# A recurrent expert layer computed in blocks of rows sorted by expert, in one core of an audio tower

## What was changed

Stage 6 loses its separate router and its loop over the experts. In its place:

- The router runs inside the stage. It ranks the tokens of each step by expert and gives each (token, choice) a row number in one of the step's regions. Region f of step t holds the sequences that last started in step f. A token goes to the region of an earlier step if the same expert was the same choice there, else to region t.
- Each region has 19 blocks of 128 rows, one expert to a block, padded. Step t computes its regions 0 to t, which makes 190 blocks in all.
- GpSimd scatters the rows of `z` to DRAM (48 indirect DMAs). Blocks are loaded from there in chunks of four, transposed, computed, and stored to DRAM. GpSimd gathers the results (48 indirect DMAs), and VectorE mixes the two choices.
- Each block loads its own weights: Wi and Wh for an older region (8 x 128 columns), Wi alone for region f = t. Wo for all experts is loaded during the layer norm, as is a second copy of Wh.
- All matmuls are f32 now. Each gate of an older region takes two matmuls of 128 columns, and of region f = t one.
- Rows of `xs` that no token writes must be zero, so stage 3 stores 20 pieces of 128 x 1216 zeros.

```diff
+            @block.gpsimd
+            def _(pool):
+                nc.gpsimd.memset(zeros[:], 0.0).then_inc(zeros_ready, 1)
+
+            @block.sync
+            def _(sp):
+                sp.wait_ge(zeros_ready, 1)
+                pieces = 0
+                for dram in cleared:
+                    flat = dram.rearrange("(p r) d -> p (r d)", p=P)
+                    for at_col in range(0, flat.shape[1], ZERO_COLS):
+                        sp.dma_start(flat[:, at_col:at_col + ZERO_COLS], zeros[:]).then_inc(stored, 16)
+                        pieces += 1
+                sp.wait_ge(stored, pieces * 16)
...
+def stage3(nc, io, K, scratch):
+    scratch["lstm_xs"] = [nc.dram_tensor(f"lstm_xs{t}", ((t + 1) * R_ROWS, P), F32, kind="Internal").ap() for t in range(STEPS)]
+    dense_attention(nc, io, K, "attn1", "attn1_b", float(P) ** -0.5, 1, P, cleared=scratch["lstm_xs"])
...
+R_TILES = 2 * TILES
+R_BLOCKS = (R_TILES * P + E2 * (P - 1)) // P
+R_ROWS = R_BLOCKS * P
+R_CHUNK = 4
+R_VALUES = 9
+R_WEIGHTS = 4
+WI_AT = (0, 3, 1, 2)
...
+def region_chunks():
+
+    out, m = [], 0
+    for t in range(STEPS):
+        for f in range(t + 1):
+            for j in range(0, R_BLOCKS, R_CHUNK):
+                width = min(R_CHUNK, R_BLOCKS - j)
+                out.append((t, f, j, width, m))
+                m += width
     return out
...
+        CHUNKS_R = region_chunks()
+        N = len(CHUNKS_R)
+        BLOCKS = [(n, t, f, j0 + i, i) for n, (t, f, j0, width, _) in enumerate(CHUNKS_R) for i in range(width)]
+        M = len(BLOCKS)
+        first_chunk = [min(n for n, c in enumerate(CHUNKS_R) if c[0] == t) for t in range(S)] + [N]
+        GATES_AT = [(0, 2, 3) if t == 0 else (0, 1, 2, 3) for _, t, _, _, _ in BLOCKS]
+        first_gate = [sum(len(v) for v in GATES_AT[:m]) for m in range(M + 1)]
+        GROUPS_R = []
+        for n, (t, f, j0, width, m0) in enumerate(CHUNKS_R):
+            for i in range(0, R_CHUNK, 2):
+                GROUPS_R.append((n, t, f, j0 + i, min(2, width - i), m0 + i))
+        group_at = {(t, f, j0 + i): q for q, (_, t, f, j0, width, _) in enumerate(GROUPS_R) for i in range(width)}
+        mix_at = {first_chunk[t + 1] + 5: t for t in range(S - 1)}
+        USES = []
+        for n in range(N):
+            USES.append(("x", n, 0))
+            if n - 2 in mix_at:
+                USES += [("y", mix_at[n - 2], half) for half in range(2)]
+        USES += [("y", S - 1, half) for half in range(2)]
...
+            def load(n):
+                t = CHUNKS_R[n][0]
+                if n == first_chunk[t]:
+                    sp.wait_ge(scattered[t], R_TILES * 16)
+                if n >= 4:
+                    sp.wait_ge(tr_full, use_at["x", n - 4, 0] + 1)
+                sp.dma_start(x[n % 4][:, 0:CHUNKS_R[n][3], :], rows(xs, n)).then_inc(x_in[n % 4], 16)
+
+            def store(n):
+                sp.wait_ge(yo_ready, n + 1)
+                sp.dma_start(rows(ys, n), yo[n % 3][:, 0:CHUNKS_R[n][3], :]).then_inc(ys_out[n % 3], 16)
+
+            def load_weights(m):
+                n, t, f, j, i = BLOCKS[m]
+                if m >= R_WEIGHTS:
+                    sp.wait_ge(g_full, m - R_WEIGHTS + 1)
+                c = f * R_BLOCKS + j
+                e = sp.value_load(table[0:1, c:c + 1], min_val=0, max_val=E - 1)
+                width = 8 * P if f < t else 4 * P if t > 0 else 3 * P
+                sp.dma_start(w[m % R_WEIGHTS][:, 0:width],
+                             lstm_w[bass.ds(e, 1), :, 0:width].squeeze(0)).then_inc(w_in[m % R_WEIGHTS], 16)
+
+            sp.wait_ge(table_ready, 1)
+            for m in range(R_WEIGHTS):
+                load_weights(m)
+            for n in range(4):
+                load(n)
...
+        @block.gpsimd
+        def _(pool):
+            for s in range(S):
+                pool.wait_ge(z_tok_ready, ((s + 1) * TILES + 3) // 4)
+                pool.wait_ge(pos_ready, s + 1)
+                for t in range(TILES):
+                    for k in range(2):
+                        c = (s * TILES + t) * 2 + k
+                        pool.indirect_dma_start(xs[s], bass.IndirectOffsetOnAxis(ap=pos[:, c:c + 1], axis=0),
+                                                z_tok[:, s * TILES + t, :], None).then_inc(scattered[s], 16)
+            for s in range(S):
+                pool.wait_ge(scattered[s], R_TILES * 16)
+            pool.wait_ge(bo_full, NCH)
+            for s in range(S):
+                stored(pool, first_chunk[s + 1])
+                if s >= 2:
+                    pool.wait_ge(mixed, (s - 1) * TILES)
+                for t in range(TILES):
+                    for k in range(2):
+                        c = (s * TILES + t) * 2 + k
+                        pool.indirect_dma_start(yt[:, s % 2, t, k, :], None, ys[s],
+                                                bass.IndirectOffsetOnAxis(ap=pos[:, c:c + 1], axis=0)).then_inc(gathered[t // 2], 16)
+                for i in range(3):
+                    pool.wait_ge(gathered[i], 4 * 16 * (s + 1))
...
+            def turn(n):
+                u = use_at["x", n, 0]
+                pe.wait_ge(x_in[n % 4], 16 * (n // 4 + 1))
+                if u >= 2:
+                    pe.wait_ge(tr_free, u - 1)
+                for i in range(CHUNKS_R[n][3]):
+                    mm = nc.tensor.transpose(tr[u % 2][:, i * P:(i + 1) * P], x[n % 4][:, i, :], K["ident"][:])
+                mm.then_inc(tr_full, 1)
...
+            def gates(m):
+                n, t, f, j, i = BLOCKS[m]
+                pe.wait_ge(w_in[m % R_WEIGHTS], 16 * (m // R_WEIGHTS + 1))
+                wm = w[m % R_WEIGHTS]
+                if i == 0:
+                    pe.wait_ge(tr_free, use_at["x", n, 0] + 1)
+                if m >= 4:
+                    pe.wait_ge(g_read, first_gate[m - 3])
+                if f < t:
+                    pe.wait_ge(h_done, group_at[t - 1, f, j] + 1)
+                bank = g_ps[m % 4]
+                for q in GATES_AT[m]:
+                    at_q = slice(q * P, (q + 1) * P)
+                    mm = nc.tensor.matmul(bank[:, at_q], wm[:, WI_AT[q] * P:(WI_AT[q] + 1) * P],
+                                          xT[n % 3][:, i * P:(i + 1) * P], start=True, stop=(f == t))
+                    if f < t:
+                        mm = nc.tensor.matmul(bank[:, at_q], wm[:, (4 + q) * P:(5 + q) * P],
+                                              kept(state, f, j, 1), start=False, stop=True)
+                mm.then_inc(g_full, 1)
+
+            def output(m, e):
+                n, t, f, j, i = BLOCKS[m]
+                pe.wait_ge(h_done, group_at[t, f, j] + 1)
+                if i == 0 and n >= 2:
+                    pe.wait_ge(yo_ready, n - 1)
+                nc.tensor.matmul(o_ps[n % 2][:, i * P:(i + 1) * P], kept(state, f, j, 1),
+                                 wo[:, bass.ds(e, 1), :].squeeze(1), start=True, stop=True).then_inc(o_full, 1)
...
+            turn(0)
+            turn(1)
+            expert = {}
+            for m in range(M + R_CHUNK):
+                if m < M:
+                    n, t, f, j, i = BLOCKS[m]
+                    c = f * R_BLOCKS + j
+                    expert[m] = pe.value_load(table[0:1, c:c + 1], min_val=0, max_val=E - 1)
+                    gates(m)
+                    if i == 0 and n + 2 < N:
+                        turn(n + 2)
+                    if i == 1 and n in mix_at:
+                        for half in range(2):
+                            turn_back(mix_at[n], half)
+                if m >= R_CHUNK:
+                    output(m - R_CHUNK, expert.pop(m - R_CHUNK))
+            for half in range(2):
+                turn_back(S - 1, half)
...
+            def gates(q):
+                n, t, f, j0, width, m0 = GROUPS_R[q]
+                if q >= 3:
+                    act.wait_ge(h_done, q - 2)
+                for i in range(width):
+                    m, j = m0 + i, j0 + i
+                    act.wait_ge(g_full, m + 1)
+                    if j == 0 and f == t:
+                        act.wait_ge(bv_ready, f + 1)
+                    for v in GATES_AT[m]:
+                        at_v = v if f == t else 4 + v
+                        nc.scalar.activation(gate[q % 3][:, v, i * P:(i + 1) * P], g_ps[m % 4][:, v * P:(v + 1) * P],
+                                             ACT.Tanh if v == 2 else ACT.Sigmoid,
+                                             bias=bv[:, f, j, at_v:at_v + 1]).then_inc(g_read, 1)
+
+            def squash(q):
+                n, t, f, j0, width, m0 = GROUPS_R[q]
+                act.wait_ge(c_ready, q + 1)
+                if q >= 2:
+                    act.wait_ge(h_done, q - 1)
+                nc.scalar.activation(tc[q % 2][:, 0:width * P], kept(cell, f, j0, width), ACT.Tanh).then_inc(tc_ready, 1)
+
+            for q in range(len(GROUPS_R) + 1):
+                if q < len(GROUPS_R):
+                    gates(q)
+                if q >= 1:
+                    squash(q - 1)
...
```

(218 more changed lines are left out.)

457 lines of the change are left out of this document (204 added, 253 removed).

## The computation

```python
def step(carry, xt):
    h, c = carry
    gates = xt @ Wi + h @ Wh + b
    i_, f_, g_, o_ = jnp.split(gates, 4, axis=-1)
    c = jax.nn.sigmoid(f_) * c + jax.nn.sigmoid(i_) * jnp.tanh(g_)
    h = jax.nn.sigmoid(o_) * jnp.tanh(c)
    return ((h, c), h @ Wo + bo)
...
logits = flat_x @ router_w + router_b
top_vals, top_idx = jax.lax.top_k(logits, K)
rw = jax.nn.softmax(top_vals, axis=1)
mask = (top_idx.T[:, None, :] == jnp.arange(E)[None, :, None]).astype(x.dtype)
expert_x = (mask[..., None] * flat_x[None, None]).reshape(K, E, S_, B_, I_)
out = run_ke(expert_x, Wi, Wh, b, Wo, bo)
out = out.reshape(K, E, N, -1)
y = jnp.einsum('ken,nk,keno->no', mask, rw, out)
```

## Baseline

| | |
|---|---|
| time before, median of 3 | 2889.21 us (2884.63 to 2900.66) |
| the profiled execution's own time | 2890.33 us |
| its span in the profile | 2888.5 us |
| busy PE (matmul) / PEld (weight load) | 2460.7 us (85%) / 1756.3 us (61%) |
| busy DVE (VectorE) / ACT (ScalarE) | 1736.0 us (60%) / 1331.0 us (46%) |
| busy POOL (GpSimd) | 349.4 us (12%) |
| mean granted TensorE clock | 0.91 |
| DMA | 288.82 MB, mean 100 GB/s |

### Profiler output for the unedited kernel

How to read it: one execution, slowest core, us unless ns; L and a number is a source line. 1 busy time by engine, 2 the same in 40 slices (tenths; PEclk the granted TensorE clock), 3 DMA queues, 4 the chain that set the end, 5 groups by cost and what they waited for, 6 DMA issues and landing times. The chain is left out here.

```text
span 2888.5 us, 48283 instructions
## 1 busy us (share of the span) xinstructions
PE 2460.7 (85%) x16558; PEld 1756.3 (61%) x16606; DVE 1736.0 (60%) x3614; ACT 1331.0 (46%) x2809; POOL 349.4 (12%) x368
## 2 busy tenths in 40 slices
PE   7289999987799987978959999997799999973995
PEld 4145555555788875744736777775566666642883
DVE  3278888863426325522548888886677776743224
ACT  2267777762124314455514555553355555531441
POOL 0000000000420330000002333232000000003233
PEclk8579999997899998989959999998899999985996
DMA  3366666642326300010030232120433223202671
GB/s 116 118 183 193 193 192 189 194 150 115 106 81 201 115 25 3 1 44 17 1 145 24 80 119 119 80 80 23 109 80 71 66 67 79 52 3 72 206 232 58
DMA packets 169014, 288.82 MB, mean 100 GB/s; under 512 B 45386, under 2 KB 127682, under 8 KB 165010
## 3 DMA queue, kind: packets, MB, share of 16 engines
q1 hardware_dynamic: 154482, 262.73, 29.4%
q0 software_dynamic: 6144, 12.60, 1.4%
q10 hardware_dynamic: 8224, 11.36, 1.3%
HBM read 168.77 MB, written 80.65 MB: 86 GB/s over the span
## 5 line engine op out<-in xcount | busy, mean ns | idle before, releaser
L3302 ACT ACTIVATE lstm_gate<-lstm_g_ps,lstm_bias 128x373 f32<-128x373 f32 x368 | 204.2, 574 | 189.0 <-PE lstm_g_ps L3262 170.5
L3880 DVE TENSOR_REDUCE caus_nmx<-caus_a_ps 128x4 f32<-128x512 f32 (+5 forms) x352 | 215.9, 642 | 107.4 <-PE caus_a_ps L3691 104.7
L3262 PE MATMUL lstm_g_ps<-lstm_state,lstm_w 128*128 128x373 f32 x640 | 257.3, 483 | 7.5 <-DVE lstm_state L3401 4.2
L3828 ACT ACTIVATE caus_probsT<-caus_s_ps 128x512 f32<-128x512 f32 (+4 forms) x352 | 189.6, 559 | 150.5 <-PE caus_s_ps L3710 147.0
L471 PE MATMUL lstm_g_ps<-lstm_xm,lstm_wi 128*128 128x374 f32 x768 | 248.6, 432 | 0.0
L3330 POOL TENSOR_TENSOR lstm_xm<-lstm_z_part,lstm_row 128x374 fp32r<-128x374 f32 x128 | 144.4, 1152 | 779.9 <-DVE lstm_z_part L463 468.3
L3691 PE MATMUL caus_a_ps<-caus_ks,caus_qs 96*128 96x128 f32 (+6 forms) x768 | 180.5, 327 | 10.5 <-DVE caus_nmx L3880 10.4
L3710 PE MATMUL caus_s_ps<-caus_qs,caus_ks 98*128 98x128 f32 (+6 forms) x768 | 186.4, 333 | 0.5 <-ACT caus_probsT L3828 0.4
L1076 DVE TENSOR_REDUCE rel_nmax<-rel_s_ps 128x1 f32<-128x746 f32 x192 | 178.8, 931 | 7.7 <-PE rel_s_ps L914 0.8
L471 PEld LDWEIGHTS lstm_g_ps<-lstm_xm,lstm_wi 128*128 128x128 f32 x768 | 142.4, 191 | 64.9 <-issue 2.6
L929 PE MATMUL rel_t_ps<-tower_ident,rel_probs 128*128 128x128 f32 x1152 | 169.2, 284 | 12.7 <-DVE rel_probs L1056 8.1
(11 more groups left out here) (465 smaller groups left out, 5143.0 us busy)
## 6 DMA issues: line engine op xcount, KB each, us to landing
lstm_row<-gates SPq DMA_DIRECT2D x16, 1536.0 KB, 13.0
moe_w<-in_moe_w SPq DMA_DIRECT2D x38, 578.0 KB, 3.8
moe_ew<-in_moe_w SPq DMA_DIRECT2D x33, 578.0 KB, 3.8
caus_qs<-caus_xh SPq DMA_DIRECT2D x128, 93.2 KB, 2.2
caus_ks<-caus_xh SPq DMA_DIRECT2D x120, 93.2 KB, 2.1
lstm_row<-gates SPq DMA_DIRECT2D x8, 1152.0 KB, 7.3
moe_x<-moe_xs SPq DMA_DIRECT2D x71, 128.0 KB, 3.7
moe_ys<-moe_yo SPq DMA_DIRECT2D x71, 128.0 KB, 1.7
```

Of the source, the lines that this page charges most:

```text
L3262: mm = nc.tensor.matmul(bank, w[e % 2][:, 4 * P + g * P:4 * P + (g + 1) * P], state[e % 2][k or 0][i][:], start=False, stop=True)
L3302: nc.scalar.activation(gate[x % 3][g][:], g_ps[n % RING][:, 0:HALF], ACT.Tanh if g == 2 else ACT.Sigmoid, bias=b[:, e, g:g + 1]).then_inc( ...
L3828: nc.scalar.activation(probsT[j][0:rows, heads[0]:heads[-1] + 1, q0 - j * P:q1 - j * P], heads_of(s_ps[at % 3][0:rows, :], heads, q1 - q0) ...
L3880: nc.vector.tensor_reduce(nmx[0:rows, slot, heads[0]:heads[-1] + 1, t:t + 1], heads_of(bank[0:rows, :], heads, k1 - k0), AX.X, ALU.max, ne ...
```

## Measured

Run time went up by 3.1%.

The changed kernel takes 2982.62 us (median of 9 runs, 2973.77 to 2993.86) against 2890.56 us for the kernel before (10 runs). The ratio is 1.0313, 95% interval 1.0292 to 1.0334: slower by 92 us. The forecast was slower too, but at 2916 us, by 27 us. Its range, 2840 to 2990 us, holds the time, and the size of the effect is off by more than a factor of three.

A forecast was written before the change was run, and what follows sets the result against it. TensorE bounded the old 480 us loop; the order of waits was to bound the new one at 472 us. 472 - 480 + 17 + 18 = +27 us gave 2916 us, 8 times in 10 between 2840 and 2990.

The forecast's parts named there:

- TensorE's work falls: Recurrent loop: f32 matmuls of 128 columns at 0.24 us, plus outputs and transposes, bring TensorE work to some 350 us.
- The order of waits takes the gain back: Recurrent loop: TensorE issues block m-4's output before block m+1's gates, and its late state takes back the saved work.
- The chain of 5.4 us a pair of blocks, 472 us for the loop: Older regions: 3.2 us from gates to state plus 2.2 us; 308 us for 57 pairs, 472 us with the rest.
- would go the other way: Recurrent loop: a lower clock in the gaps, or each block's register loads, would oppose the faster 2845 us case; no size.
- Transfers allow little better: Older blocks: 655 KB of weights and rows in 2.7 us need 243 GB/s, just above another sorted stage's 229.
- The front: Before the first block: 12 scatters, a load and a longer ranking add some 17 us to the 40 us stretch.
- The tail: Behind the last block: a store, 12 gathers, a mix and transposes add 18 us.

## Afterwards

### Why the forecast had the direction and not the size

**The main cause.** The changed kernel is 92 us slower because TensorE works in program order, and issues the output matmul of a block only four blocks behind its gates. The state of that block is not ready then. TensorE waits (72.0 us in the loop), and behind the wait it loads the next expert number into a register with nothing queued to cover it. With the output issued six blocks behind, and the same work otherwise (VectorE copies outputs out one pair later), the kernel took 2864.2 us in place of 2982.6 us: 118 us less, and 1% faster than the kernel before. The recurrent loop fell from 522.6 to 402.6 us, against 480.4 us before the change. Of these 120 us, 72.6 came off when the register load alone was taken away. The 50 us that the change adds around the loop (25.5 in front, 24.6 behind) remain.

**TensorE's work falls: right.** The forecast had some 350 us of matmul work by a cost of 0.24 us for an f32 matmul of 128 columns. TensorE's records of the loop show 395 us busy at a granted clock of 0.95; with the outputs six blocks behind, the same matmuls are busy for 354 us at 0.98. Part of the 395 us lies in the gaps: an output before one such gap is busy for 0.48 us, where queued matmuls start 0.22 us apart.

**The order of waits takes the gain back: right, and shown.** The forecast named the output of block m-4 as the point that holds TensorE, and the chain from gates over activations, cells and state to that output. In the changed kernel TensorE waits 72.0 us there, with the outputs six blocks behind 7.6 us.

**The chain of 5.4 us a pair of blocks, 472 us for the loop: the step that failed.** The forecast added up one pair's activations, VectorE operations, hand-overs, output and next gates. The sum put the register load at nothing, without a reason, and named it only as something that "would go the other way". With the load alone taken from TensorE, the loop took 450.0 us; with it 522.6 us. The missing term is 72.6 us, or 0.76 us for each pair of blocks. The other terms were 22 us too high together and hid part of it: without the load the older regions took 297 us against a forecast of 323 us with mixing, the regions f = t of the later steps 114 against 120 us, and step 0 took 38.6 against 29 us. One load has a median of 0.30 us, and 0.75 us pass from its start to the next gates at the median, with a register operation, an assertion and a semaphore check in between. A load sits on the path only behind a wait: with the outputs six blocks behind, taking it away gave 2.5 us. The Trainium skill, in the page "TensorE: Matmul & The Clock Gate" (section "Architectural detail: the array is 16× 32×32, not 1× 128×128"), gives TensorE a queue of 64 instructions. The trace agrees in kind, not on the number, which no run here shows: all 190 register loads start while a matmul runs, and their cost shows where nothing is queued behind it (72.6 us against 2.5 us). The Trainium skill's page "DMA: Bandwidth & Descriptors" (section "Latency and other measured facts") gives such a load a floor of about 600 ns. The trace has a minimum of 294 and a median of 302 ns, so the measurement decides.

**"Transfers allow little better": wrong.** The forecast read 243 GB/s, what its pace of blocks needs, as close to a limit because another stage ran at 229 GB/s. That was only that stage's need: TensorE was busy for 38.8 of 40 us there. With the outputs six blocks behind, an older region moved 306 GB/s. Loading under a fifth of the weight bytes left the changed kernel at 2979.8 us. Transfers are the next bound, not this one: after the waits for states were gone, the same cut was worth 25.9 us.

**The front: +17 us forecast, +25.5 us measured, for another reason.** The forecast counted 12 scatters, a load and a longer ranking before the first block. The scatters of step 0 are issued from 1487.0 to 1502.9 us, and the first rows are back at 1507.0 us. The start of the loop at 1531.6 us waits for TensorE's own preparation: three rounds of one-column matmuls for the start states (11.9, 13.8 and 13.8 us), the last right before the first block, at a granted clock of 0.50. With that last round cut to an eighth the front lost 15.3 us, 11.9 of them in that round.

**The tail: +18 us forecast, +24.6 us measured.** The parts foreseen (a store, 12 gathers, a mix and transposes) are there. The last gathers of the changed kernel, on GpSimd, and the next stage's first matmul:

```profile
2062.24 0.95 POOL L3312 DMA_INDIRECT lstm_yt<-lstm_ys,lstm_pos  x1 [177.14 <-DMA lstm_ys<-lstm_yo]
2063.49 0.95 POOL L3312 DMA_INDIRECT lstm_yt<-lstm_ys,lstm_pos  x1 [0.30 <-issue]
...
2076.00 0.95 POOL L3312 DMA_INDIRECT lstm_yt<-lstm_ys,lstm_pos  x1 [0.30 <-issue]
```

```profile
2079.97 0.66 PE L3387 MATMUL lstm_tr<-tower_ident,lstm_yt 128*128 128x128 f32 x2 [2.61 <-DVE lstm_yt L3668]
2086.89 3.45 PE L279 MATMUL ln_d<-tower_hT,tower_center 128*128 128x373 f32 x5 [6.27 <-PEq L3141]
```

Twelve gathers follow each other at 1.25 us, not at the 0.96 us that one is busy, which is 3.5 us more. After the last add to `h` at 2081.1 us the next stage starts only at 2086.9 us. GpSimd's record of that stretch is a drain at the end of the stage, from 2078.7 to 2086.6 us, and the semaphore waits of the other engines at that point end 0.2 us after it. That the drain holds the next stage was not tested by itself. The trace of the kernel before already had it: two other stages there end in gathers, and a drain of 7.9 us follows each time (at 1043.5 and 2861.5 us).

### What to carry to other kernels

When a dense loop is cut into small blocks, write out which instruction of an in-order engine waits for the slowest chain, and how many blocks lie between the two; a lag two blocks too short cost 120 us here, more than the saved matmul work. Put every register load that sits behind such a wait into the sum: it cost 2.5 us in all while matmuls were queued, and 72.6 us, with the work behind it, where they had run out. And take a transfer rate seen in another stage as that stage's need until its DMA engines are shown busy: 229 GB/s at a share of 0.71 was no limit, and at 306 GB/s and 0.94 waits for weights had begun (27.0 us in the loop).

### What the hardware showed that was not expected

- A register load on TensorE takes 0.30 us at the median and up to 1.2 us, and costs 0.76 us per pair of blocks behind a wait (loop 522.6 against 450.0 us) but 2.5 us in all under queued matmuls (402.6 against 400.1 us).
- Sixty-four f32 matmul records of a single column take 13.8 us at a granted clock of 0.50, 11.9 us at 0.58 and, in a first round of the run that cut the third one short, 9.1 us at 0.78. Time and clock multiply to 6.9, 6.9 and 7.1 us, so an estimate for the full clock is 0.11 us a record. The 128-column outputs of another stage take 0.12 us a record (74.1 us for 608): a single column is hardly cheaper than 128.
- At the end of a stage, GpSimd's last gathers are followed by a 7.9 us drain on GpSimd, here and in two other stages. In the stage changed here the next stage starts 5.8 us after the last work on `h`.
